# Half-slot steps for the chain between attention and the experts in batches 1 to 6, and an earlier preparation of batch 3

## The edit

`CHAIN` is now a table with about half a slot from step to step (from slot 23.9 to 38.4); the former places (23.9 to 43.9) are kept as `SPREAD_CHAIN` for batches 0 and 7. The four last steps, after the experts, keep their places in `SUMS`. The steps of `PREPARE` of batch 3 that lie before -12.0 come four slots earlier. Three waits are changed or added for buffers that are used in a new order: the store of the shares waits for the experts of two batches back, the copy of the shares for the first expert block of the batch before and for the store of its shares in place of all its expert inputs, and the attention output for the third residual of the batch before.

```diff
 CHAIN = [
+    (23.9, "heads_all"), (24.4, "attn_mm"), (24.9, "res_a"), (25.4, "stats_b"), (25.9, "norm_b"),
+    (26.4, "lora_t"), (26.9, "route"), (27.4, "outer"), (27.9, "outer_t"), (28.6, "lora_mm"), (28.9, "stats_bo"),
+    (29.4, "res_b"), (29.9, "stats_c"), (30.9, "norm_c"), (31.6, "wkv_t"), (31.65, "delta"),
+    (31.9, "mix_k"), (32.1, "wkv_k"), (32.4, "mix_v"), (32.6, "wkv_v"), (32.9, "mix_r"), (33.1, "wkv_r"),
+    (33.15, "wkv_num"), (33.6, "wkv_gate"), (34.1, "wkv_mul"), (34.4, "wkv_out"), (34.9, "stats_co"),
+    (35.4, "res_c"), (35.9, "stats_d"), (36.4, "norm_d"), (36.9, "moe_t"), (37.4, "gate"),
+    (37.9, "share"), (38.4, "share_t")]
+
+SPREAD_CHAIN = [
     (23.9, "heads_all"), (24.9, "attn_mm"), (25.5, "res_a"), (26.0, "stats_b"), (26.6, "norm_b"), (27.4, "lora_t"),
     (28.4, "route"), (28.9, "outer"), (29.9, "outer_t"), (30.9, "lora_mm"), (31.3, "stats_bo"), (31.9, "res_b"),
     (32.4, "stats_c"), (33.4, "norm_c"), (33.9, "wkv_t"), (33.95, "delta"), (34.6, "mix_k"), (34.9, "wkv_k"),
     (35.2, "mix_v"), (35.9, "wkv_v"), (36.3, "mix_r"), (36.6, "wkv_num"), (36.9, "wkv_r"), (37.5, "wkv_gate"),
     (38.3, "wkv_mul"), (38.9, "wkv_out"), (39.4, "stats_co"), (40.0, "res_c"), (40.5, "stats_d"), (41.2, "norm_d"),
-    (41.9, "moe_t"), (42.9, "gate"), (43.4, "share"), (43.9, "share_t"),
+    (41.9, "moe_t"), (42.9, "gate"), (43.4, "share"), (43.9, "share_t")]
+SUMS = [
     (MOE_AT + 16.36, "expert_sum"), (MOE_AT + 17.1, "yt"), (MOE_AT + 17.4, "stats_do"), (MOE_AT + 17.9, "res_d")]
...
+            if b == 3 and at < -12.0:
+                at -= 4.0
...
-        for at, name in CHAIN:
+        for at, name in (SPREAD_CHAIN if b in (0, BATCH - 1) else CHAIN) + SUMS:
             add(base + at, name, b)
...
             def store_shares(b):
                 sp.wait_ge(S["misc_free"], use("share_t", b) + 1)
+                if b >= 2:
+                    sp.wait_ge(S["x_share_s"], at(b - 1, 0, EXPERTS))
...
             def shares_copied(b):
                 if b > 0:
-                    act.wait_ge(S["x_share_s"], at(b, 0, EXPERTS))
+                    act.wait_ge(S["y_mm"], at(b - 1, 1, UNITS_E))
+                    act.wait_ge(S["shares_stored"], at(b, 0, 1) * 16)
...
             def attn_bias(b):
+                if b > 0:
+                    dve.wait_ge(S["res_c"], at(b, 0, 1))
```

## The program it belongs to

```python
x = x + ln(attention(ln(x)))   # 16 heads of 8, softmax(q k / sqrt(8) - slope*|i-j|) v, out projection
x = x + ln(lora(ln(x)))        # x W + b, plus 8 rank-8 terms weighted by a softmax router
x = x + ln(wkv(ln(x)))         # own layer norm, token shift, k v r, num = num*td + exp(k)*v,
                               # den = den*td + exp(k), out = (sigmoid(r) * num/den) Wo
x = x + ln(moe(ln(x)))         # 8 experts 128 -> 512 -> 128, relu, top-2 gates, mean over experts
```

## The kernel as it stood

| | |
|---|---|
| median of three runs | 1098.49 us |
| profiled execution: its own time, its span | 1095.07 us, 1093.3 us |
| TensorE (PE) busy | 982.8 us, 90% |
| VectorE (DVE) busy | 606.2 us, 55% |
| ScalarE (ACT) busy | 592.6 us, 54% |
| GpSimd (POOL) busy | 481.3 us, 44% |
| mean granted TensorE clock | 0.963 of full speed |
| chain of waits that ended last | PE 70%, DVE 14%, POOL 5%, ACT 4% |

### Its profile

The page is one execution under the profiler, slowest core; times in us unless marked ns, Lnnn a source line. Parts: engine busy times, 40 slices in busy tenths (PEclk is TensorE's granted clock), DMA queues, the critical chain, the costliest instruction groups (busy, mean ns, idle before and its releaser), DMA issues.

```text
span 1093.3 us, 13910 instructions
## 1 busy us (share of the span) xinstructions
PE 982.8 (90%) x4174; PEld 362.5 (33%) x4176; DVE 606.2 (55%) x2076; ACT 592.6 (54%) x1148; POOL 481.3 (44%) x871
## 2 busy tenths in 40 slices
PE   6887876678899988999799998999999999989997
PEld 2221122133233332334233332334233333544443
DVE  2587676785576563864576563864677444334100
ACT  4556655555555546565565546565556565534332
POOL 5235545553555355453545345443645363332110
PEclk8999988999999999999999998999999999999998
DMA  2313310211021101211121100201100110110110
GB/s 58 114 43 89 86 34 8 59 37 52 21 65 48 54 21 36 61 30 49 30 62 52 54 21 27 70 30 40 40 20 2 40 40 20 34 44 10 40 48 10
DMA packets 42306, 46.47 MB, mean 43 GB/s; under 512 B 7803, under 2 KB 31598, under 8 KB 40878
## 3 DMA queue, kind: packets, MB, share of 16 engines
q1 hardware_dynamic: 42230, 45.57, 15.0%
HBM read 37.40 MB, written 7.73 MB: 41 GB/s over the span
## 4 chain that ended last, share of the span: by engine, by line
PE 70%; DVE 14%; POOL 5%; ACT 4%; SPq 3%; issue 3%; DMA 0%; POOLq 0%; ACTq 0%; DVEq 0%
PE ps L779 66%; DVE biased L1104 5%; PE ps L790 2%; DVE den L1200 2%; SPq L427 1%; PE ps L904 1%; DVE x_res L1071 1%; ACT normed_a L707 1%; ACT probs L694 1%; DVE normed_do L1071 1%; POOL rstd_c L545 1%; POOL rstd L572 1%; POOL rstd_a L545 1%; DVE stats_c L1061 1%; DVE stats_do L1061 1%
## 5 line engine op out<-in xcount | busy, mean ns | idle before, releaser
L1104 DVE CUSTOM_DVE_ANT_0 biased<-ps,band 128x512 bf16<-128x512 f32 x512 | 329.3, 683 | 248.3 <-PE ps L779 247.5
L602 POOL TENSOR_TENSOR probs<-probs,near 128x128 f32<-128x128 f32 x512 | 248.8, 492 | 352.8 <-ACT probs L694 344.5
L694 ACT ACTIVATE probs<-ps 128x512 f32<-128x512 f32 x512 | 277.8, 597 | 34.9 <-PE ps L779 33.3
L779 PE MATMUL ps<-hidden,w 128*128 128x512 f32 x512 | 281.8, 632 | 0.0
L779 PE MATMUL ps<-x_share,w 128*128 128x512 f32 x512 | 266.9, 603 | 15.7 <-ACT hidden L749 15.4
L749 ACT ACTIVATE hidden<-ps 128x512 f32<-128x512 f32 x256 | 152.7, 596 | 224.0 <-PE ps L779 223.1
L779 PE MATMUL ps<-q_stack,k_stack 62*128 62x512 bf16 x512 | 165.7, 397 | 21.4 <-ACT probs L694 19.7
L779 PE MATMUL ps<-k_stack,q_stack 60*128 60x512 bf16 x512 | 163.1, 395 | 16.4 <-DVE maxima L1104 15.6
L779 PE MATMUL ps<-probs,v_aug 128*9 128x512 f32 x1024 | 141.1, 625 | 2.6 <-POOL probs L602 2.6
L779 PEld LDWEIGHTS ps<-hidden,w 128*128 128x128 f32 x512 | 83.0, 190 | 150.2 <-issue 84.5
L779 PEld LDWEIGHTS ps<-x_share,w 128*128 128x128 f32 x512 | 90.3, 192 | 97.4 <-issue 75.3
(11 more groups left out here) (233 smaller groups left out, 944.0 us busy)
## 6 DMA issues: line engine op xcount, KB each, us to landing
x_row<-shares SPq DMA_DIRECT2D x64, 256.0 KB, 3.5
qk_parts_dram<-qk_parts SPq DMA_DIRECT2D x84, 64.0 KB
q_stack<-qk_parts_dram SPq DMA_DIRECT2D x42, 128.0 KB
k_stack<-qk_parts_dram SPq DMA_DIRECT2D x42, 128.0 KB
w<-in_w SPq DMA_DIRECT2D x16, 256.0 KB, 4.2
x_in<-in_x SPq DMA_DIRECT2D x8, 256.0 KB, 4.5
q_stack<-max_parts SPq DMA_DIRECT2D x128, 2.0 KB
x_skip<-in_x SPq DMA_DIRECT2D x8, 256.0 KB, 3.6
```

The source lines that it names most:

```text
L602: pool.tensor_tensor(block_, block_, near[:, head(g, r), :], ALU.mult).then_inc(S["near_done"], 1)
L694: act.activation(probs[:, step % 2, r, :], ps[:, BANK_EXP[v % 2], :], ACT.Exp, scale=SLOPES[head(step // NT, r)]).then_inc(S["exp_done"], 1)
L779: return pe.matmul(out, lhs, rhs, start=start, stop=stop, skip_group_check=True, **kw)
L1104: dve.tensor_tensor_reduce(biased[:, u % 4, :], ps[:, bank_of_max(UNITS * b + u), :], band[:, (NT - 1 - i) * P:(NT - 1 - i) * P + SEQ], 1. ...
```

## Measured

New time over old: 0.9886, so faster.

| | before | changed |
|---|---|---|
| median | 1098.63 us (1096.31 to 1099.24, 4 runs) | 1086.43 us (1082.84 to 1087.15, 4 runs) |
| ratio | | 0.9886, 95% interval 0.9868 to 0.9905 |
| profiled execution: own time, span | 1095.07 us, 1093.3 us | 1086.06 us, 1084.3 us |
| mean granted clock | 0.963 | 0.954 |
| TensorE / VectorE busy | 982.8 / 606.2 us | 986.8 / 623.7 us |

The account below looks back on a forecast made before the run. TensorE was taken to set the pace, busy 115.64 of 123.40 us a period, so only waits and lost clock could go: 1098.5 - 21.5 + 6 = 1083 us, 8 times in 10 between 1069 and 1095.

Parts of the forecast that it names:

- the four waits for `hidden`: TensorE's waits for `hidden` behind GpSimd's stats_c and stats_a: 15.4 us in all before, all four expected to go.
- batch 3's own collision: Batch 3's partner keeps the spread chain, so batch 3 is prepared four slots earlier; no separate size was given.
- 21.5 us, 5.35 each with the clock: Gain from ending TensorE's four waits for `hidden`: 4 x (3.85 us wait + 1.5 us clock) = 21.5 us.
- 1.5 us of clock: In the 4 us behind each `hidden` wait the granted clock is 0.62, worth 0.38 x 4 = 1.5 us more.
- VectorE, crowded in the wkv stretch: From mix_k to wkv_out, new waits cost 1 us in each of six batches: 6 us; slower side 33 us, chance 0.13.
- the maxima: In the crowded VectorE stretch, new waits for maxima and the product before wkv_out: 1 us in each of six batches.
- The sum: Whole kernel: 1098.5 - 21.5 + 6 = 1083 us, from the `hidden` waits gained and the VectorE waits added.
- the earlier preparation of batch 3: Batch 3 is prepared four slots earlier because its partner keeps the spread chain; no cost was given for it.

## Looking back

### Why the prediction was right, and where it missed

**Result.** The forecast was 1083 us (1069 to 1095); the kernel took 1086.43 us, ratio 0.9886 (0.9868 to 0.9905). Main cause: the order of work on GpSimd. In the kernel before, the statistics for the preparation of a later batch (stats_a) queued on GpSimd behind the two inverse roots of the layer norm ahead of wkv (norm c), ScalarE stood 5.77 us for them, and TensorE 4.00 us for `hidden`, the activations of an expert block, which ScalarE then made late. With that collision alone taken away, by moving only three preparation steps of batches 4 to 7 and leaving every chain spread, the kernel took 1079.30 us against 1097.33. The half-slot steps alone shortened the same wait as well: with the collision put back under them TensorE stood 1.73 us.

**That the four waits for `hidden` go: right.** The changed kernel has none of them. When the collision was put back under the half-slot steps, three waits for `hidden` of 1.7 us came back and the time rose to 1094.17 us. The four waits belong to batches 4 to 7; batch 3's own collision, which the forecast named beside them, showed as a wait of 5.68 us for the exponentials.

**That they are worth 21.5 us, 5.35 each with the clock: the clock right, the wait a little too large.** (4 x 5.35 is 21.4.) The collision removed by itself shortened a steady period of 16 slots by 4.0 us (123.40 to 119.41) and the kernel by 18.0 us. TensorE's busy time in the period fell by 1.7 us, where 1.5 us of clock were forecast; its idle time fell by 2.3 us and not by 3.85, because other waits grew: those for the row maxima from 1.2 to 1.9 us, those for GpSimd's `probs` from none to 1.0.

**That VectorE, crowded in the wkv stretch (from `mix_k` to `wkv_out`), takes back 1 us in each of six batches: the size there was about right, the sign of the whole was not.** VectorE was busy 15.88 of 16 us there and TensorE lost 1.09 us. The new waits in a period were for `mixed` (1.1 us) and `heads` (0.6), both made by VectorE, and not for the maxima, as the forecast had it. Against the kernel with the collision alone removed, the half-slot steps ended more than they cost: waits for `xs_t`, `h_t_b` and `probs` of 2.8 us a period, and of 1.5 us for the maxima. So beyond the collision they brought 2.5 us a period, 119.41 to 116.90. The forecast looked for what half-slot steps cost and not for the small waits that they end.

**The sum had no term for the opening: that step was wrong, and it is why the time lies above the forecast.** The forecast counted the earlier preparation of batch 3 as a help and did not look at the opening. From slot 24 to slot 63 the changed kernel took 7.7 us more, against 19.6 us gained later. The earlier preparation of batch 3, tried alone in the kernel before, made it slower: 1101.70 us against 1098.39. From slot 23.9 to 43.9, undoing this part shortened the changed kernel's 125.9 us to 121.3, undoing the half-slot chain of batch 1 to 120.7, and undoing both to 117.2, as before (117.5). With both undone the kernel took 1078.77 us, 7.7 us less than the full change. The waits behind this are of the very kind that the change removes elsewhere: ScalarE is held by GpSimd ahead of a normalization, and the exponentials are late behind it. Batch 3's part put two such waits of TensorE (2.99 and 3.02 us) in place of one of 5.68; batch 1's part made one of 3.24 us where the longest had been 1.83. Behind the waits of 2.99 and 3.24 us the mean granted clock was 0.59 for 11 us.

**The nearness of the number is in part luck.** With both opening parts undone the kernel gained 19.6 us (1078.77 against 1098.39) and not the 15.5 us of the sum, as the cost put on VectorE did not show on balance; the opening, which was not in the sum, then took back 7.7 us. The two misses have opposite signs.

Left open: whether batch 1 could keep its spread chain without the wait for `hidden` of 3.5 us that comes back with it, by a slightly later stats_a for batch 4 alone, and whether moving the three preparation steps would add to the half-slot steps with both opening parts undone (1079.30 and 1078.77 us each by itself). Neither was tried.

### What to carry to other kernels

When in-order engines share a planned list, look at each short step that feeds ScalarE through a slow small one (here GpSimd's inverse roots, 1.01 us each, in chains with operations of mostly 0.20 us). Two such steps 0.1 slot apart made TensorE stand 4.00 us in the steady state (1.73 under the half-slot steps), against the 1.09 us that it lost where VectorE was full. Such a collision can be undone by moving the few steps that queue; before moving a whole chain, try that move alone. Then look at what the move meets at its new place: batch 3's preparation left one collision of 5.68 us and made two of 3 us.

And price a wait with the clock behind it. In the opening, waits of 2.99 and 3.24 us were followed by 11.6 and 11.3 us at 0.59, which an estimate from these rows puts at 4.6 to 4.8 us more (11.6 x 0.41 and 11.3 x 0.41). The price is not fixed: with batch 3's preparation put back, the same wait for the exponentials behind `normed_d` (3.23 us) was followed by 11.2 us at 0.77, an estimated 2.6 us.

### What the runs showed of the hardware

The same kind of wait cost different clock. Behind the 4.00 us wait in the steady state of the kernel before the clock was low for about 4 us (0.62 from 535 to 539 us, 1.00 after it); behind the 3.24 us wait in the opening of the changed kernel its mean was 0.59 for 11.3 us, in which TensorE was busy 9.71 us. Why the two differ is not shown. In the Trainium skill, "TensorE: Matmul & The Clock Gate", Part 1, section "What's actually happening", the clock has two levels, and low is the one to which the engine falls back when it was idle. The windows agree with the two levels: of the stretches of 6 us in the opening none stands below 0.50, half the full clock, and means between 0.50 and 1.00 fit a stretch that has some of each.

VectorE and GpSimd slow each other down. The second residual's additions `x_res` of VectorE (128x128, two inputs in SBUF beside a scalar) took 341 ns in the median before and 539 ns after, the longest 545 and 1369 ns (shortest, median, longest in the view of one tile):

```profile
L1071 DVE SCALAR_TENSOR_TENSOR x_res<-normed_ao,rstd_bo,x_attn x32: 338/341/545, 175.1 to 969.8; 128x128 f32<-128x128 f32 x32
```

```profile
L1087 DVE SCALAR_TENSOR_TENSOR x_res<-normed_ao,rstd_bo,x_attn x32: 340/539/1369, 188.8 to 961.5; 128x128 f32<-128x128 f32 x32
```

The traces show what goes with it. Of the 128 residual additions of a kernel (`x_attn`, `x_res` twice, `normed_do`), those with no GpSimd instruction beside them took 353 ns at most, in both kernels (68 before, 40 after); those beside a GpSimd product for `probs` took 536 and 539 ns in the median, and those beside GpSimd's `x_share`, 1.26 us long, took up to 1.37 us. VectorE's busy time grew from 74.22 to 77.57 us a period for the same 254 instructions. The timeline of the changed kernel shows the other side as well:

```profile
536.69 0.74 DVE L1197 SCALAR_TENSOR_TENSOR mixed<-delta,mix_r,xs_t 128x512 f32<-128x512 f32 x1
536.75 2.33 POOL L617 TENSOR_TENSOR probs<-probs,near 128x128 f32<-128x128 f32 x2
...
537.36 1.48 DVE L1209 TENSOR_TENSOR_SCAN num<-td_row,kv 128x512 f32<-128x512 f32 x1
...
539.82 0.95 POOL L617 TENSOR_TENSOR probs<-probs,near 128x128 f32<-128x128 f32 x2 [0.73 <-ACT probs L709]
```

GpSimd's pair of products takes 2.33 us beside VectorE's two-input operations and 0.95 us a little later. The Trainium skill, "GPSIMD Engine Reference", section "1. Specifications", says that GpSimd shares its SBUF interfaces with VectorE and contends with VectorE instructions that have two SBUF inputs; these rows agree. The denser chain thus cost VectorE 3.35 us a period here without any new work.
